# A four-layer loop written out, and softmax exponentials taken per group of 64 columns, in a one-core vision tower kernel

### What is the reference?

```python
for i in range(LAYERS):                       # LAYERS = 4
    x1 = spectral_conv(h, w1, w2)
    x2 = jnp.einsum('bchw,oc->bohw', h, conv_w[i]) + conv_b[i][None, :, None, None]
    h = layer_norm(x1 + x2, ln_g[i], ln_b[i])  # over channels
    if i < LAYERS - 1: h = gelu(h)
```

```python
score = jnp.einsum('bnqh,btqh->bnth', q, k) * d ** (-0.5)
attn = jax.nn.softmax(score, axis=1)
av = jnp.einsum('bnnh,bnqh->bnqh', attn, v)
```

### Which lines change?

Two edits. The layers' hardware loop becomes a Python loop, so that its three passes stand one behind the other in each engine's program; `l` is then a number, and the addresses and waits are made of `g` alone. The loop over groups stays. In the attention block the subtraction and the sum on DVE go. DVE multiplies the eight maxima of a step by minus the scale (128x8, into `gates[:, 5]`), and ACT takes the exponential straight from PSUM, in eight instructions of 64 columns, each with its group's negated maximum as bias and its sum as a second output. PE now gets a bank back when the exponentials of eight steps before have ended, not the subtraction, and the new wait for `c_msk` on ACT keeps the slots of `shifted`.

```diff
         def program(eng, embed, layer, last, mlp):
             with eng.Fori(0, GROUPS) as g:
                 embed(g)
-                with eng.Fori(0, LAYERS - 1) as l:
+                for l in range(LAYERS - 1):
                     layer(g, l)
...
-                    with sp.Fori(0, LAYERS - 1) as l:
+                    for l in range(LAYERS - 1):
...
                     if n >= 8:
-                        pe.wait_ge(c_sub, n - 7)
+                        pe.wait_ge(c_exp, n - 7)
...
                         if n >= 4:
-                            dve.wait_ge(c_msk, n - 3)
-                        dve.tensor_tensor(shifted[:, n % 4, :].rearrange("p (g s) -> p g s", s=S), b,
-                                          mx.unsqueeze(2).to_broadcast(G8), ALU.subtract).then_inc(c_sub, 1)
+                            dve.wait_ge(c_exp, n - 3)
+                        dve.tensor_scalar(gates[:, 5, 8 * (n % 4):8 * (n % 4) + 8], mx, -float(D) ** -0.5, None, ALU.mult).then_inc(c_neg, 1)
...
                         dve.wait_ge(c_exp, d + 1)
-                        dve.tensor_reduce(gates[:, 2, 8 * d:8 * d + 8], e, AX.X, ALU.add).then_inc(c_sum, 1)
...
-                dve.wait_ge(c_sum, NS_)
+                dve.wait_ge(c_exp, NS_)
...
                 for n in range(NS_):
-                    act.wait_ge(c_sub, n + 1)
-                    act.activation(shifted[:, n % 4, :], shifted[:, n % 4, :], ACT.Exp, scale=float(D) ** -0.5).then_inc(c_exp, 1)
+                    act.wait_ge(c_neg, n + 1)
+                    if n >= 4:
+                        act.wait_ge(c_msk, n - 3)
+                    for g in range(8):
+                        at = 8 * (n % 4) + g
+                        ex = act.activation(shifted[:, n % 4, S * g:S * g + S], ps[n % 8][:, S * g:S * g + S], ACT.Exp,
+                                            bias=gates[:, 5, at:at + 1], scale=float(D) ** -0.5,
+                                            accum_out=gates[:, 2, 8 * n + g:8 * n + g + 1])
+                    ex.then_inc(c_exp, 1)
```

More of the change, by code:

```diff
@@ L1271, in _ @@
                     act.copy(qk[:, sec, hp, r:r + 512], ps[n % 8][:, :]).then_inc(a_e1, 1)
-        c_full, c_max, c_sub, c_exp, c_sum, c_msk, c_dg, c_rc, c_at = sems(
-            "sc", "full", "max", "sub", "exp", "sum", "msk", "dg", "rc", "at")
+        c_full, c_max, c_neg, c_exp, c_msk, c_dg, c_rc, c_at = sems(
+            "sc", "full", "max", "neg", "exp", "msk", "dg", "rc", "at")
         NS_ = NT // 2 * 2
```

### Where does the old version spend its time?

One profiled execution on the slowest core, in us unless ns is written; L12 is line 12 of the kernel. 1 busy time (PEld: TensorE's weight loads), 2 busy tenths in 40 slices (PEclk: granted clock), 3 DMA queues, 4 the chain that ended last, 5 costly groups with the idle time before them and its releaser, 6 DMA issues. The chain is left out here.

```text
span 4605.7 us, 101008 instructions
## 1 busy us (share of the span) xinstructions
PE 3890.6 (84%) x39477; PEld 2992.3 (65%) x39477; DVE 2226.8 (48%) x4633; ACT 2019.6 (44%) x3050; POOL 659.7 (14%) x444
## 2 busy tenths in 40 slices
PE   0099999998999999989999999899999995686168
PEld 0078888843888888348888872588888625562046
DVE  6544444532454455225445451344544504968756
ACT  1144454466444444654544447454454472221012
POOL 0001221220022122100212230011221300001020
PEclk9999999999999999999999999999999997588579
DMA  8511211110021020102112001020210001000000
GB/s 200 185 27 63 73 34 64 43 56 4 22 84 64 24 82 22 57 2 74 33 64 83 24 22 57 22 65 22 84 64 22 22 3 32 1 1 0 0 1 10
DMA packets 168531, 208.43 MB, mean 45 GB/s; under 512 B 156387, under 2 KB 158664, under 8 KB 159859
## 3 DMA queue, kind: packets, MB, share of 16 engines
q1 hardware_dynamic: 166370, 178.13, 13.5%
q10 hardware_dynamic: 1680, 23.60, 2.1%
HBM read 142.57 MB, written 59.12 MB: 44 GB/s over the span
## 5 line engine op out<-in xcount | busy, mean ns | idle before, releaser
L821 ACT ACTIVATE h<-tp,gb 128x512 f32<-128x512 f32 x640 | 551.3, 867 | 345.2 <-PE tp L493 339.7
L845 POOL TENSOR_TENSOR rstd<-var,mhalf 128x16 f32<-128x16 f32 x192 | 558.7, 2910 | 42.9 <-POOL var L842 42.9
L485 PEld LDWEIGHTS main<-convw,h 128*128 128x128 f32 x3072 | 380.9, 197 | 149.4 <-issue 149.4
L784 DVE TENSOR_REDUCE ssum<-sq 128x16 f32<-128x512 f32 x512 | 345.7, 682 | 273.2 <-ACT sq L809 270.3
L842 POOL TENSOR_TENSOR var<-ssum,eps 128x16 f32<-128x16 f32 x192 | 41.6, 217 | 3018.7 <-DVE ssum L784 3018.7
L534 PE MATMUL main<-fwd_w,pix 128*128 128x96 f32 x4096 | 464.8, 276 | 7.0 <-ACT pix L626 7.0
L534 PEld LDWEIGHTS main<-fwd_w,pix 128*128 128x128 f32 x4096 | 459.8, 192 | 10.2 <-DVE pix L626 8.6
L493 PE MATMUL tp<-ident,xn 128*128 128x128 f32 x2560 | 405.9, 282 | 51.8 <-DVE xn L775 21.5
L485 PE MATMUL main<-convw,h 128*128 (+1 forms) x3072 | 428.6, 288 | 0.0
L452 PE MATMUL aux<-inv_r,yd 96*48 96x64 f32 x8192 | 419.9, 256 | 5.2 <-DVE zq L626 2.3
L452 PEld LDWEIGHTS aux<-inv_r,yd 96*48 96x48 f32 x8192 | 388.8, 185 | 43.3 <-issue 34.7
(11 more groups left out here) (264 smaller groups left out, 5989.4 us busy)
## 6 DMA issues: line engine op xcount, KB each, us to landing
mixw<-mix_scratch SPq DMA_DIRECT2D x15, 4608.0 KB, 15.0
y_scratch<-t_w SPq DMA_DIRECT2D x256, 144.0 KB
yd<-y_scratch SPq DMA_DIRECT2D x32, 1152.0 KB, 7.1
mix_scratch<-mixw SPq DMA_DIRECT2D x64, 288.0 KB, 4.7
mixw<-mix_scratch ACTq DMA_DIRECT2D x1, 4608.0 KB, 13.5
h<-in_L_tok_w1r ACTq DMA_DIRECT2D x6, 576.0 KB, 10.1
h<-in_L_tok_w1i ACTq DMA_DIRECT2D x6, 576.0 KB, 10.2
h<-in_L_tok_w2r ACTq DMA_DIRECT2D x6, 576.0 KB, 18.7
```

Source lines behind the costliest of these rows:

```text
L485: mm = pe.matmul(bank[:, 128 * i:128 * i + 128], h[:, (u * S + 4 * c + i) * 128:(u * S + 4 * c + i) * 128 + 128], convw[:, layer, :] if l ...
L784: dve.tensor_reduce(ssum[:, c % 4, :], sq[:, c % 2, :].rearrange("p (n c) -> p n c", c=CH), AX.X, ALU.add).then_inc(red_done, 1)
L821: act.activation(out, in_, fn, bias=gb[:, 1, stage:stage + 1] if l is None else gb[:, 1, bass.ds(stage, 1)], scale=gb[:, 0, stage:stage + ...
L845: pool.tensor_tensor(rstd[:, c % 4, :], var[:, c % 4, :], mhalf[:, :], ALU.pow).then_inc(rstd_done, 2)
```

### How long did it take before?

| | |
|---|---|
| time, median of 3 runs | 4603.88 us (4601.17 to 4608.25) |
| the profiled execution, its own time | 4607.51 us |
| its span, first to last instruction | 4605.7 us |
| mean granted TensorE clock | 0.942 |
| busy share of the span: PE, DVE, ACT, POOL | 84%, 48%, 44%, 14% |
| tokenizer's four groups | some 230 to 3796 us |
| attention scores' block | some 3914 to 4021 us |

### What happened to the run time?

New time over old: 0.9842, so faster.

The changed kernel takes 4530.28 us (median of 4 runs, 4529.08 to 4533.59) where the kernel before, run beside it, takes 4602.52 (4600.42 to 4608.25). The ratio is 0.9842, with a 95% interval of 0.9825 to 0.9859: 72 us less, where 64 were forecast and 4540 was the time. The profiled execution took 4529.8 us, with a span of 4528.0; against the profiled span of before that is 77.7 us, because that execution of before was some 5 us above its median.

What follows compares the result with a forecast made beforehand. PE was taken to bound the tokenizer and DVE the attention block. From the median of 4603.9 us, 46.6 for the written-out loop (30.05 + 15.4 + 1.2) and 18.1 for the exponentials leave 4539.2, rounded to 4540; range 4524 to 4590.

Steps and rivals of the forecast that it cites:

- What bounds the kernel: Whole kernel: PE bounds the tokenizer, busy 84% of the span; DVE bounds the attention block, busy 101.41 of 103.63 us.
- Part 1, step 1: Between layers: PE's idle time at the eight taken loop branches goes, 30.05 us.
- Step 2 and 3: Unit 0's main part, passes two and three: clock dips behind branches and ACT's table loads go, together 15.4 us.
- Pass one: Unit 0's main part in pass one: L809 table load goes, L821 load stays; 0.3 us four times, 1.2 us.
- Part 2: Attention block: exponentials with sums on ACT, which bounds it at 2.6 us a step; 18.1 us gained.
- its own case: Attention block: the forecast's case, a step of 2.4 to 3.2 us; chance 0.65.
- the 0.2 us a step: Attention block: added to ACT's 2.4 us step for hand-over between steps and a slightly dearer write-out, making 2.6.
- The floor that the prediction gave PE: Attention block: PE needs 2.57 us a step at the 1.2 GHz level, the limit if ACT is quicker.
- the free write-out: Attention block rival: sum's write-out nearly free, DVE or PE bounds; gain 19 to 32 us, 4525 to 4538; chance 0.09.
- the series case: Attention block rival: write-out in series with exponentials, 0.52 us a group, 4.15 a step; 4589 us; chance 0.16.
- the slower one: Attention block rival: each ACT instruction waits for the previous one's announced end, 0.74 us a group; 4645 us; chance 0.04.
- The case that the stall stays: Between layers, rival: PE's stall stays though the loop is written out; part 1 gives some 8 us, 4578; chance 0.05.

Runs made afterwards that it cites:

- e9_tok: e5_groups with the wait for the result (tok) DMAs moved from the embedding's first copies to the first copy that writes pix; 4474.42 us (0.9712).
- e3_pe: The kernel before with the layers' loop written out on PE alone, the other engines keeping theirs; 4570.48 us (0.9927).
- e7_first: The kernel before with only the layers' first pass written out and a loop over the other two, on all engines; 4559.5 us in a single run.
- e4_act: The kernel before with the layers' loop written out on ACT alone, PE keeping its branch; 4600.40 us (0.9988).
- e8_idle: The changed kernel with two semaphore waits that make PE idle between layers without a branch; 4581.0 us in a single run.
- e6_nosum: The changed kernel without the exponentials' second output, denominators left out, so no true softmax; attention block 68.85 us, 9.4 less.
- e11_pool: e9_tok without ACT's second output, the sums back on DVE and the mask product on GpSimd; 4462.84 us (0.9692).
- e2_exp: The changed kernel with the layers' loop put back, so the attention edit alone; 4581.93 us (0.9953).
- e5_groups: The changed kernel with the loop over groups written out too; 4503.73 us (0.9778).

### Why was the prediction right, and where it was off?

**What bounds the kernel** held. PE did in the tokenizer, and DVE in the attention block. One reading was incomplete: between layers is not the only place where PE idles. At each change of group it waits too, for 2.7 to 3.2 us at the jump back and then for 6.3 to 7.0; the forecast did not need that place, but e9_tok got 25 us out of it.

**Part 1, step 1**, 30.05 us for the stalls: 30.6. That PE's taken branch was the cause was argued from the fall-through; e3_pe and e7_first have now shown it, by taking away PE's branches alone and one of two on all engines. The Trainium skill's 108 ns for a compare-and-branch (Advanced Engine Details and Errata, Control Flow Timing) holds here for neither: a taken one on PE costs 3.5 to 4.0 us, one that falls through shows 82 ns.

**Step 2 and 3**, 15.4 us: 16.9. How they share it depends on what is taken away first: 8.7 for the dips and then 8.2 for the loads (e3_pe), or 1.3 for the loads and then 15.6 for the dips (e4_act). That the forecast took both as one term kept it right. The reason given for the dip, the idle time, was right (e8_idle).

**Pass one** is the mis-sized term: 1.2 forecast, 4.8 measured. Of 54.83 - 53.99 = 0.84 us a group I had given 0.3 to the load at L809, which goes, and 0.54 to the one at L821, which stays. e4_act shows that the load at L809 alone costs 1.1 us a pass; it stands ahead of the first Square and of all that hangs on it. The one at L821 costs little: with it in place pass one takes 53.64, as long as pass three without it (53.63). And unit 1's main part was no fair measure: without the load unit 0's is shorter than its 53.99.

**No cover was lost.** Between the layers PE shows no wait for another engine in the place of the stall. Unit 1's main part in pass three alone grew, from 53.99 to 54.23 us, and why was not tried.

**Part 2**: the working gave 0.205 us for an exponential, measured 0.197 without the write-out; 0.095 for an overlapping write-out, measured 0.093 to 0.099. The step from these was 2.4 us, measured 2.32 to 2.37, just outside the 2.4 to 3.2 that the forecast had given its own case. The error is the 0.2 us a step that I put on top for a hand-over between steps: ACT's instructions run through from one step to the next, since the next negated maxima are ready long before. Without it the block's gain would have been 18.1 + 32 x 0.2 = 24.5, measured 25.4. That ACT would be next in line, ahead of DVE with its 2.16 us, was right, by a narrow margin. DVE's own step is 2.12 to 2.15 us in e6_nosum (68.85 / 32). The floor that the prediction gave PE, 2.57 us a step at the 1.2 GHz level, was misread: it is the length of a merged row in a step that had 3.24 us of time. In e11_pool PE makes 14 steps of 32 matmuls in one go at that level, 2.03 us each (PE's timeline, then its window with the clock):

```profile
3823.78 28.37 PE L1293 MATMUL bank<-big 64*64 64x64 f32 x448 [0.45 <-ACT lv L1340]
...
3824.00:3852.00 28.00, 28.00 (x448) 0.50 0.01 2
```

In the forecast this floor lay just under the 2.6 us of ACT and did not enter; it entered the rival of the free write-out, as its gain of 19 us. The Trainium skill's figures (ScalarE: Activation LUTs, What ACT_TABLE_LOAD costs) gave by estimate 0.24 for the exponential and so a step 0.3 us too long; with input in PSUM the measured 0.197 decides.

**The rivals**: the series case (0.52 us a group) and the slower one (0.74) are out at 0.29. The free write-out is out too, but not by the time: 4530.28 lies in the range of that rival, 4525 to 4538, and the block's gain of 25.4 in its 19 to 32. What decides is e6_nosum, which shows the write-outs' price, 9.4 us of the block. The case that the stall stays is out.

The two errors of size point the same way, 3.6 and 7.3 us. All terms together miss by 13.0 us in the span (77.7 against 64.7). That 4540 lies only 10 from 4530.28 is in part luck: the profiled execution of before, which the 77.7 are counted from, ran 5 us above its median, and by the medians the change brought 72.2.

### What carries over to other kernels?

Look at the bottleneck engine's branch instructions among the sequencer rows: a taken branch that shows microseconds there, with idle time behind it that no semaphore ends, was paid here once for every pass, and again in the clock; look apart from it for table loads that stand in the loop. A branch with a longer wait behind it, like PE's at the change of group, cost nothing that showed. Two costs at one place need not add up: take each away alone and both together. Price a chain of short instructions by their starts, as a duration less the overlap of neighbours, and put no margin on top for hand-overs where the producer is ahead. And when a step has moved to a second engine, ask whether a third is idle: with the write-outs gone and the mask product on GpSimd the block went from 78 to 65 us (68.85 where the sums are merely left out, e6_nosum).

### What did the runs show of the hardware?

A ScalarE activation with a second output is followed by an ACTIVATION_READ_ACCUMULATOR, which adds 0.093 to 0.099 us from start to start. Over 256 such pairs the recorded durations rose from 0.31 to 1.16 us by 6 ns a pair for some 17 steps and then stood still, and there the spacing rose by the same 6 ns, from 0.290 to 0.296. Without the write-outs durations grew as well, by 8 ns an exponential, as long as ACT did not wait (0.31 to 0.56 us over 32), at a spacing of 0.197. A queue that fills behind instructions started faster than they end, and is full in the end, would do that; no run tests it.

The TensorE clock fell to the 1.2 GHz level for a few microseconds after 8.2 us of idle time in four of four cases (e8_idle), after 3.4 to 4.0 us in 28 of 28 (eight each in the kernel before, e2_exp and e4_act, four in e7_first), and after 1.48 us in one of four (e8_idle).

SyncE issued eight DMAs in 5.07 us with the group's number written out (e5_groups, e9_tok) and in 6.83 with it in a register (the changed kernel).
